# GpSimd's stores of the second part of the key staging wait for SyncE's stores of the first part

## What was changed

GpSimd waits for one more semaphore before its part of the staging: the three stores of SyncE's part must have landed. The loads that stand behind this point in GpSimd's order move with it: that of the down weights (`load_down`) directly.

```diff
             def stage_rest():
+                pool.wait_ge(S["scratch_head"], 16 * 3)
                 pool.wait_ge(S["c_kh"], 2)
                 pool.wait_ge(S["c_kl"], 2)
                 for a, part in enumerate((kh, kh, kl)):
```

## The program it belongs to

```python
x = x + jnp.tanh(g_xattn[0]) * _L0_xattn_ref(_layernorm(x), ctx_512, ctx_512, L0_xattn_Wc, L0_xattn_bc)
x = x + jnp.tanh(g_ffn[0]) * _L0_ffn_ref(_layernorm(x), L0_ffn_w_gate, L0_ffn_w_up, L0_ffn_w_down)
x = x + jnp.tanh(g_xattn[1]) * _L1_xattn_ref(_layernorm(x), ctx_512, ctx_512)
x = x + jnp.tanh(g_ffn[1]) * _L1_ffn_ref(_layernorm(x), L1_ffn_gate_w, ...)
# attention, both layers (all of the context is attended to):
scores = jnp.einsum('bghsd,bgtd->bghst', qh, kh) * scale
out = jnp.einsum('bghst,bgtd->bghsd', jax.nn.softmax(scores, axis=-1), vh)
```

## The kernel as it stood

| what | value |
|---|---|
| time, median of 3 runs | 634.66 us (632.16 to 634.94) |
| time of the profiled execution | 637.59 us, span 635.7 us |
| TensorE busy | 562.2 us (88%) |
| VectorE, ScalarE, GpSimd busy | 457.5, 437.5, 245.2 us |
| GpSimd's own DMA queue (q0) | 7.10 MB, 4.0% of 16 engines' span |
| idle of TensorE before the score matmuls (L1018), put down to `qt<-mt` | 21.9 us |
| longest of these waits, in the first unit | 17.86 us, up to 34.93 us |
| share of the 16 DMA engines that was busy, 24 to 28 us | 0.92, at 183 GB/s |
| the same, 20 to 24 us | 0.29, at 88 GB/s |

### One profiled run, no edit

How to read it: one execution, slowest core, us unless ns; L and a number is a source line. 1 busy time by engine, 2 the same in 40 slices (tenths; PEclk the granted TensorE clock), 3 DMA queues, 4 the chain that set the end, 5 groups by cost and what they waited for, 6 DMA issues and landing times.

```text
span 635.7 us, 10821 instructions
## 1 busy us (share of the span) xinstructions
PE 562.2 (88%) x3536; PEld 443.7 (70%) x3536; DVE 457.5 (72%) x1168; ACT 437.5 (69%) x828; POOL 245.2 (39%) x499
## 2 busy tenths in 40 slices
PE   2056789989999999999999999999999999999896
PEld 2034567767777878777777778787777777777675
DVE  4135887785968778786868687787868687877454
ACT  2144666657776877777677868777776768678962
POOL 3324653442524435351615344352515253442130
PEclk9996999989999999999999999999999999999999
DMA  5726105000000001000000000010000000000000
GB/s 137 210 70 223 35 4 109 19 10 18 12 24 10 21 9 29 8 18 19 18 19 12 22 12 21 8 29 8 19 8 11 8 10 10 13 8 2 10 8 18
DMA packets 23566, 20.00 MB, mean 31 GB/s; under 512 B 9256, under 2 KB 22232, under 8 KB 23000
## 3 DMA queue, kind: packets, MB, share of 16 engines
q1 hardware_dynamic: 20440, 11.53, 6.4%
q0 software_dynamic: 2592, 7.10, 4.0%
q10 hardware_dynamic: 480, 0.69, 0.4%
HBM read 12.61 MB, written 3.67 MB: 26 GB/s over the span
## 4 chain that ended last, share of the span: by engine, by line
PE 66%; DVE 11%; ACT 10%; issue 4%; POOL 3%; SPq 3%; DMA 2%; DVEq 0%; ACTq 0%; POOLq 0%
PE bank L940 14%; PE bank L943 12%; PE bank L948 11%; PE bank L1029 7%; PE bank L942 6%; PE bank L1018 6%; PE bank L994 5%; PE bank L990 2%; ACT L856 2%; ACT pt L856 2%; DMA qt<-mt 2%; SPq L497 2%; DVE ht_lo L1434 1%; DVE pmin L1356 1%; DVE pmax L1355 1%
## 5 line engine op out<-in xcount | busy, mean ns | idle before, releaser
L1291 DVE TENSOR_REDUCE mx<-bank 128x4 f32<-128x512 f32 x192 | 126.3, 681 | 50.0 <-PE bank L990 39.0
L856 ACT ACTIVATE pt<-bank 128x512 f32<-128x512 f32 x192 | 108.4, 606 | 27.3 <-PE bank L1018 24.6
L1018 PE MATMUL bank<-qt,k 128*128 128x512 f32 x192 | 76.7, 434 | 26.6 <-DMA qt<-mt 21.9
L940 PE MATMUL bank<-w_r,at_hi 128*128 128x352 f32 x256 | 90.8, 356 | 4.4 <-DVE ht_lo L1434 2.2
L943 PE MATMUL bank<-w_r,at_lo 128*128 128x352 f32 x256 | 82.5, 323 | 0.0
L905 ACT ACTIVATE ht_hi<-bank 128x512 fp32r<-128x512 f32 (+1 forms) x96 | 50.4, 542 | 32.6 <-PE bank L948 32.4
L1336 DVE SCALAR_TENSOR_TENSOR work<-bank,cw,work 128x176 f32<-128x176 f32 x128 | 44.4, 396 | 36.9 <-ACT work L922 19.1
L1434 DVE TENSOR_TENSOR ht_lo<-bank,ht_hi 128x512 fp32r<-128x512 f32 (+1 forms) x96 | 57.9, 617 | 12.0 <-ACT ht_hi L905 11.9
L940 PEld LDWEIGHTS bank<-w_r,at_hi 128*128 128x128 f32 x256 | 48.4, 189 | 22.3 <-ACT work L922 10.9
L661 POOL TENSOR_TENSOR q<-a_xn,q 128x256 f32<-128x256 f32 x16 | 17.1, 1071 | 120.0 <-ACT q L834 120.0
L1018 PEld LDWEIGHTS bank<-qt,k 128*128 128x128 f32 x192 | 35.3, 193 | 39.0 <-issue 29.4
(11 more groups left out here) (151 smaller groups left out, 1444.8 us busy)
## 6 DMA issues: line engine op xcount, KB each, us to landing
w_r<-in_w POOLq DMA_DIRECT2D x1, 3168.0 KB, 10.7
x<-in_x SPq DMA_DIRECT2D x16, 128.0 KB, 2.1
work<-in_w_up SPq DMA_DIRECT2D x2, 1024.0 KB, 6.0
k<-kd SPq DMA_DIRECT2D x128, 12.0 KB
out<-y SPq DMA_DIRECT2D x16, 128.0 KB, 1.7
w_r<-in_w POOLq DMA_DIRECT2D x1, 1536.0 KB, 6.9
k<-kd SPq DMA_DIRECT2D x56, 24.0 KB, 1.8
pt<-in_w_down POOLq DMA_DIRECT2D x1, 1024.0 KB, 12.4
```

What stands on the lines that cost most here:

```text
L856: act.activation(pt[:, g, :], PV[g % 2][:, :], ACT.Exp, scale=float(HD[L]) ** -0.5)\
L940: pe.matmul(o, a_hi, w_hi, start=first, stop=False, skip_group_check=free)
L1018: pe.matmul(PV[g % 2][:, :], k_[:, g, :], qt[b][:, g // (G[L] // 2), :], start=True, stop=True)\
L1291: dve.tensor_reduce(o, QK[(1 + m) % 2][:, :].rearrange("p (g t) -> p g t", t=T), AX.X, ALU.max, negate=True).then_inc(S["a_r"], step)
```

## On the chip

New time over old: 0.9909, so faster.

The kernel after takes 629.14 us (median of 4 runs, 627.08 to 629.55), beside 634.8 us for the kernel before (median of 4, 632.16 to 635.08). The ratio is 0.9909, with a 95% interval of 0.9884 to 0.9933: 5.7 us faster.

What follows compares the result with a forecast made beforehand. TensorE bounds the kernel over the whole span, but in the first unit it idles for the row maxima. The sum was 634.7 - 7 + 1 = 628.7, taken as 628.5 us, range 624 to 634.5.

Steps and rivals of the forecast that it cites:

- one against traffic: The change holds GpSimd's stores and weights' load back until SyncE's stores have landed, so the first unit's maxima land first.
- all 2.2 MB: GpSimd's stores and load of the weights, issued from 23.02 and at 24.98 us, together stand in the maxima's way.
- The 7 us of an earlier start: In the first unit, TensorE's wait for the row maxima ends some 7 us sooner.
- SyncE's landing at 25 us: SyncE's stores, last issued at 22.12 us, land at 25 us: 2.1 us of an ordinary transfer and a little more.
- the maxima at 27.5 us: First unit's maxima, close behind the stores in SyncE's queue, land at about 27.5 us, before GpSimd's bytes get going.
- The 1 us given back: Keys of sequence 2 and the second unit's maxima run into the delayed traffic, costing about 1 us.
- the argument from the fixed order and a busy TensorE: After the first unit the rest follows in fixed order, bound by TensorE, so the shift should reach the end.
- GpSimd's longer wait: At GpSimd's part of the staging: it has nothing else to do until 44 us, so waiting longer costs nothing.
- The strongest way to lose: SyncE's stores land early, maxima meet traffic merely 3 us later: TensorE starts near 38 us, kernel about 638 us.

Runs made afterwards that it cites:

- second profile of the kernel before: The kernel before, unchanged, profiled again in another execution: 634.6 us, span 632.7 us, TensorE's second round at 32.33 us.

## Afterwards

### Why the prediction was right, point by point

**The main cause.** The change is worth 5.7 us because it issues GpSimd's three stores and its load of the down weights 1.9 us later (24.92 us in place of 23.02), and that lets the row maxima of the first unit, issued by SyncE at 23.2 to 24.4 us, land before GpSimd's bytes move (the first at 26.3 us). The maxima then land 1.64 us after the second of their two issues, and TensorE goes on at 25.58 us. Without the hold they are caught, and took 10.46 us: between 26 and 30 us GpSimd's queue had 94.7% of the time of the 16 DMA engines and SyncE's 1.0%, and TensorE went on at 34.93 us in one profile and at 32.33 us in another. The Trainium skill, DMA: Bandwidth & Descriptors, section Issuing engines are not separate DMA queues, says that transfers issued by any engine run on the same 16 DMA engines and interleave; the trace agrees in so far as 31 packets of SyncE's queue moved among 222 of GpSimd's in those 4 us.

**Is it the order in time, or the landing that is waited for?** The prediction called the hold one against traffic, and that is right. With 1.9 us of clearing ahead of the stores and no wait at all, TensorE went on at 26.19 us and the kernel took 627.4 us (ratio 0.9847, interval 0.9796 to 0.9899). With the maxima issued ahead of SyncE's stores and GpSimd's stores left at 23.13 us, it went on at 23.80 us, and the kernel took 626.36 us (0.983, 0.9786 to 0.9873), though SyncE's stores landed only at about 36 us. The landing of SyncE's stores matters only by its moment. With 0.95 us of clearing nothing was gained (0.9984, 0.9957 to 1.0011): the stores were issued 0.25 us after the first of the two maxima transfers. With the 1.9 us of clearing it was 0.54 us, in the kernel after 24.92 - 23.18 = 1.74 us, and both had the whole gain. GpSimd's packets start about 1.4 us after the issue: at 25.1 us with 0.95 us of clearing, where the maxima would have needed until about 25.8 us undisturbed, and at 25.7 us with 1.9 us of clearing, where they landed at 26.06 us.

**Which of GpSimd's transfers does it.** The prediction named all 2.2 MB. The stores are enough: with the weights' load moved to about 50 us and no hold, TensorE went on at 32.00 us (ratio 0.9979, interval 0.9949 to 1.0009). The load of 1 MB ahead of the maxima does about half of it: with the weights' load issued at 22.66 us and the stores held to 24.54 us, TensorE went on at 29.43 us (0.9943, 0.9919 to 0.9966), and up to 28 us GpSimd's queue moved hardly anything but the load. What reaches the DMA engines first delays the maxima; a read does so as well as a write.

**The 7 us of an earlier start.** The prediction put SyncE's landing at 25 us (24.92 measured), the maxima at 27.5 us (about 25.4) and the gain at 7 us. It also took the maxima for one transfer, issued at 23.71 us and 10.46 us on its way; there are two, and the 10.46 us count from the second issue at 24.33 us. Between the profiles it is 34.93 - 25.58 = 9.35 us, or 32.33 - 25.58 = 6.75 us against the second profile of the kernel before. The first profile was of an execution of 637.6 us, 2.8 us over the median, and its wait was 2.6 us longer than in the second profile; the estimate for the maxima was 2 us too late, and the two errors cancelled. That the 7 us came out so close is luck: 32.33 us less the predicted 27.5 us would have been 4.8 us. Of the 6.75 us, 0.44 us is not the change's either: in the profile after SyncE had issued the first of the maxima transfers at 23.18 us and in that second profile at 23.62 us.

**The 1 us given back.** The size is near, but the cause was named wrongly. The prediction laid it on the keys of sequence 2 and the second unit's maxima, which now run into the delayed traffic. They do: the second unit's wait rose from 0.88 to 3.10 us. But GpSimd's part of the second query comes later still. From TensorE's going on to its use of that query it took 17.84 us, and the same 17.84 us with the weights' load out of the way, where the wait for the maxima was 1.43 us. In the two profiles of the kernel before it took 17.73 and 18.29 us, so against the second of them the lead at that point was 50.62 - 43.42 = 7.20 us, and nothing had been given back.

The loss comes behind that point, and it goes with the clock of TensorE. Followed by VectorE's write of the first layer's attention result, the lead over the second profile of the kernel before is 6.47 us at the second sequence (62.96 to 56.49) and 5.70 us at the third (81.04 to 75.34). In the profiles compared here the granted clock is at its lower level of 1.2 GHz (0.50) for 10 to 14 us from about the second unit's wait on. In the kernel after it stayed there for 6.1 us more once TensorE had the second query (to 49.5 us), and from there to the write it took 56.49 - 43.42 = 13.07 us. In the second profile of the kernel before and in the kernel with 1.9 us of clearing it stayed there for 4.6 us, and the same stretch took 12.34 and 12.35 us. Then the clock of the kernel after fell once more. The columns are TensorE, weight load, VectorE, ScalarE, GpSimd, granted clock, DMA share and GB/s, first of the kernel after:

```profile
60.00:64.00 4.00, 2.12 (x11) 1.15 (x9) 3.23 (x3) 3.09 (x5) 3.59 (x3) 0.90 0.11 31
64.00:68.00 4.00, 4.00 (x22) 2.83 (x21) 3.06 (x8) 1.62 (x4) 2.99 (x6) 0.68 0.21 48
```

And of the kernel with 1.9 us of clearing:

```profile
60.00:64.00 4.00, 2.10 (x12) 1.32 (x11) 3.23 (x2) 2.75 (x5) 3.85 (x3) 1.00 0.13 32
64.00:68.00 4.00, 3.69 (x23) 2.08 (x23) 3.37 (x9) 2.11 (x6) 2.67 (x7) 1.00 0.18 44
```

In the kernel after the granted clock was 0.90 and 0.68, so part of the stretch was at the lower level; both profiles of the kernel before have 1.00 from 60 to 100 us. TensorE had been busy for 2.12 of the 4 us from 60 to 64 us. In the kernel with 1.9 us of clearing it had been busy for 2.10 of the same 4 us and the clock stayed at 1.00. The step from the second to the third sequence took 75.34 - 56.49 = 18.85 us with the dip and 74.92 - 56.82 = 18.10 us without it. That is 0.7 us for the longer stay at the lower level and 0.75 us for the dip, most of what was given back. Both are read off profiles of single executions, and no run set the clock. It is in keeping with them that three of the four executions of the kernel after had a mean granted clock of 0.984 and took 629.1 to 629.6 us, and the fourth had 0.989 and took 627.1 us.

**Does the lead reach the end?** Yes. Against the second profile of the kernel before, the lead is 5.70 us at the third sequence and 5.39 us at the last, and it never leaves 5.2 to 5.8 us in between; the spans differ by 632.7 - 627.3 = 5.4 us. This is as the argument from the fixed order and a busy TensorE had it. GpSimd's longer wait cost nothing, as forecast: it has issued its loads by 27.8 us, and its next work comes at 34.95 us.

**The strongest way to lose**, maxima that fall into traffic which is merely later, did not happen: the hold gave 1.9 us. It was not far off, since with 0.95 us of clearing in place of the hold TensorE went on at 32.89 us and nothing was gained.

**What stays open.** Why SyncE's queue gets so little beside GpSimd's was not settled: that GpSimd's bytes delay the maxima is shown, how they do it is not. The Trainium skill, DMA: Bandwidth & Descriptors, section Queues, rings and completion order, says that each DMA engine goes round the queues that have work, a packet at a time. That would give each queue about as many packets as the other while both have work on an engine; the profile has 222 against 31 in 4 us. It does not show on how many engines SyncE's queue had any, nor whether what it counts as a packet is a packet in that page's sense.

### What to carry to other kernels

A transfer of a few KB that an engine waits for should be issued, and through, before another queue puts a megabyte on the DMA engines; look at the share of each queue in the stretch where it is under way. If the bulk isn't needed soon, a short hold on it can return more than it costs: here 1.9 us of hold returned 7 to 9 us of waiting and 5.7 us of the kernel's time, and moving the small transfer ahead in its own queue returned more (ratio 0.983 against 0.9909). A hold that is tied to some other transfer's landing works by its moment alone, so check how much room it leaves.

### What the runs showed of the hardware that was not expected

- Two queues with work did not come near to equal shares: 94.7% against 1.0% in the kernel before, 26 to 30 us. In the stretch of 26 to 27 us GpSimd's queue moved 23 packets in 100.1% of the time of 16 engines, so 16 / 23 = 0.70 us of an engine for each packet of about 6 KB.
- The effect looks like a step in time (one profile each): bulk stores issued 0.25 us after the first of the small transfers delayed them to 32.8 us (24.14 and 8.62 on the chain), and stores issued 0.54 us after it left them their 1.62 us. The times agree, with ratios of 0.9984 and 0.9847.
- GpSimd's instructions take several times as long beside VectorE's split of the up weights (two subtractions, 4.50 us): one subtraction of 128x256 took 2.70 us begun beside it in the kernel before and 0.72 us behind it in the kernel after, and a select on 128x64 took 0.40 us ahead of it in the kernel before and 2.36 us beside it in the kernel after. The Trainium skill, GPSIMD Engine Reference, section Key points, says that GpSimd shares its SBUF interfaces with VectorE and that the two contend when VectorE's instruction has two SBUF inputs; the trace agrees, by those durations.
